# Pairwise field products on eight cores: own lists of 54.5 pairs on 13 fields, with columns read from a table through registers

## Chip, cores and metric

The kernel runs on the 8 cores of one Trainium2 chip. Time is the device time of the slowest core in microseconds (us); lower is better. The cores exchange nothing. Each has its own inputs, its own outputs and the same program.

## What is computed

There are 30 fields, each a 512 x 128 matrix (batch by dimension), and one 128 x 128 weight for each of the 435 pairs of fields, all in f32:

```python
pairs = np.array(list(combinations(range(30), 2)))   # 435
v_i = feature_emb[:, idx_i]                          # (512, 435, 128)
v_j = feature_emb[:, idx_j]
proj = jnp.einsum('bpd,ped->bpe', v_i, W)            # W: (435, 128, 128)
return proj * v_j
```

## The kernel before

All data lie transposed, with the dimension on the 128 partitions and the batch along a row. A field is 512 columns, a weight 128 columns, and a column of 128 partitions in f32 is 512 B. One step t works off one pair (i, j). TensorE (PE) multiplies `weight(t)` with field i into PSUM bank t modulo 8; for f32 the trace shows each such product as two LDWEIGHTS and two MATMUL records. VectorE (DVE) multiplies that bank with field j and writes 512 columns of `results`.

Every core runs the same list `PAIRS`: 57 steps on 14 slots. `FIELDS_OF_CORE` says which fields lie in the slots of each core, so the slot's columns are constants in the program. The lists cover all pairs but one, and some pairs twice or not at all usefully (a pair of two equal slots or in the wrong order counts for nothing). The remaining pair, `SHARED_PAIR`, is cut into 64 rows for each core: a last, short step with its own weight and two pieces of fields.

The order of work:

- SP issues 13 loads one after the other (line 123), without waiting. A load k brings the weights of some steps and one or two fields, as one block of memory with contiguous rows. Load 0 holds field 0 and the weight of step 0; load 1 holds fields 1 and 2 and two weights; load 3 is the fourth and holds the weights of steps 6 to 9.
- SP then issues 15 stores (line 137): 14 of 4 steps each (1024 KB), and one of step 56 with the shared piece (288 KB). Each waits until DVE has finished its steps (`multiplied`). All loads and stores go through SP's queue, in order.
- PE waits for DVE's zeroing of a tile, runs 6 products of zeros as a warm-up (line 144), then the steps. Before the first step of a load it waits for that load, and before step t of 8 or more it waits for DVE to have finished step t - 8, whose bank it writes over. Where both waits stand, one is a separate instruction (line 152).
- DVE waits for field j where it is used first, then for `projected`, and multiplies (line 167; line 171 for the short last step).

Of the kernel before, what the change touches and what calls it, by code (L numbers as in the profile page):

```python
# [4 lines left out]

F32 = mybir.dt.float32
ALU = mybir.AluOpType

FIELDS = 30
BATCH = 512  # L10
DIM = 128
CORES = 8
BANKS = 8

PAIRS = (
# [13 lines left out]
)  # L31

FIELDS_OF_CORE = (
# [8 lines left out]
)  # L42

SHARED_PAIR = (4, 5)
SHARED_ROWS = BATCH // CORES

STEPS = len(PAIRS)
SLOTS = len(FIELDS_OF_CORE[0])  # L50

LOADS = (
    ((0,), 1), ((1, 2), 2), ((3,), 3), ((4,), 4), ((5,), 4), ((6,), 5), ((7,), 6),
    ((8,), 4), ((9,), 5), ((10,), 5), ((11,), 6), ((12,), 6), ((13,), 6),
)
STORES = (4,) * 14 + (1,)

FIRST_MULTIPLIES = {j: t for t, (i, j) in reversed(list(enumerate(PAIRS)))}  # L60

WARM_UP = 6

# [1 line left out]
def starts(sizes):  # L65
    return [sum(sizes[:n]) for n in range(len(sizes))]


LOAD_STEPS = starts([n for _, n in LOADS])
STORE_START = starts(STORES)  # L70
STORE_END = [a + n for a, n in zip(STORE_START, STORES)]
assert LOAD_STEPS[-1] + LOADS[-1][1] == STORE_END[-1] == STEPS

SLOT_COL, W_COL, LOAD_COL, SLOT_LOAD, W_LOAD = {}, {}, [], {}, {}
_col = 0
for _k, (_slots, _n) in enumerate(LOADS):
    LOAD_COL.append(_col)
    for _t in range(LOAD_STEPS[_k], LOAD_STEPS[_k] + _n):  # L80
        W_COL[_t], W_LOAD[_t] = _col, _k
        _col += DIM
    for _s in _slots:
        SLOT_COL[_s], SLOT_LOAD[_s] = _col, _k
        _col += BATCH
SHARED_COL = _col
INPUT_COLS = SHARED_COL + DIM + 2 * SHARED_ROWS
LOAD_END = LOAD_COL[1:] + [INPUT_COLS]
RESULT_COLS = STEPS * BATCH + SHARED_ROWS


def build(nc, in_dram, out_dram):
    with ExitStack() as ctx:  # L93
        inputs = ctx.enter_context(nc.sbuf_tensor("inputs", [DIM, INPUT_COLS], F32))
        results = ctx.enter_context(nc.sbuf_tensor("results", [DIM, RESULT_COLS], F32))
        zeros = ctx.enter_context(nc.sbuf_tensor("zeros", [DIM, DIM], F32))
        projections = ctx.enter_context(nc.psum_tensor("projections", [DIM, BANKS * BATCH], F32))
        shared_w = inputs[:, SHARED_COL:SHARED_COL + DIM]
        shared_x_i = inputs[:, SHARED_COL + DIM:SHARED_COL + DIM + SHARED_ROWS]
        shared_x_j = inputs[:, SHARED_COL + DIM + SHARED_ROWS:INPUT_COLS]  # L100
        shared_result = results[:, STEPS * BATCH:RESULT_COLS]

        loaded = [ctx.enter_context(nc.semaphore(f"loaded_{k}")) for k in range(len(LOADS))]
        warm_up_zeroed = ctx.enter_context(nc.semaphore("warm_up_zeroed"))
        projected = ctx.enter_context(nc.semaphore("projected"))
        multiplied = ctx.enter_context(nc.semaphore("multiplied"))
        stored = ctx.enter_context(nc.semaphore("stored"))

        block = ctx.enter_context(nc.Block())

        def field(s):
            return inputs[:, SLOT_COL[s]:SLOT_COL[s] + BATCH]

        def weight(t):
            return inputs[:, W_COL[t]:W_COL[t] + DIM]

        def bank(t):
            return projections[:, (t % BANKS) * BATCH:(t % BANKS + 1) * BATCH]

        def load(engine, k):  # L120
            a, b = LOAD_COL[k], LOAD_END[k]
            block_of = in_dram[DIM * a:DIM * b].rearrange("(p c) -> p c", p=DIM)
            engine.dma_start(inputs[:, a:b], block_of).then_inc(loaded[k], 16)  # L123

        @block.sync
        def _(sp):
            for k in range(len(LOADS)):
                load(sp, k)


            for g in range(len(STORES)):
                last = g == len(STORES) - 1
                a = STORE_START[g] * BATCH
                b = RESULT_COLS if last else STORE_END[g] * BATCH
                sp.wait_ge(multiplied, STEPS + 1 if last else STORE_END[g])
                block_of = out_dram[DIM * a:DIM * b].rearrange("(p c) -> p c", p=DIM)
                sp.dma_start(block_of, results[:, a:b]).then_inc(stored, 16)
            sp.wait_ge(stored, 16 * len(STORES))

        @block.tensor  # L140
        def _(pe):
            pe.wait_ge(warm_up_zeroed, 1)
            for n in range(WARM_UP):
                pe.matmul(bank(BANKS - 1)[:, 0:DIM], zeros[:, :], zeros[:, :], start=True, stop=True)  # L144

            for t, (i, j) in enumerate(PAIRS):

                assert SLOT_LOAD[i] <= W_LOAD[t]
                if t in LOAD_STEPS:
                    pe.wait_ge(loaded[W_LOAD[t]], 16)  # L150
                if t >= BANKS:
                    pe.wait_ge(multiplied, t - BANKS + 1)
                pe.matmul(bank(t), weight(t), field(i), start=True, stop=True).then_inc(projected, 1)  # L153

            pe.wait_ge(multiplied, STEPS - BANKS + 1)
            pe.matmul(bank(STEPS)[:, 0:SHARED_ROWS], shared_w, shared_x_i,  # L156
                      start=True, stop=True).then_inc(projected, 1)

        @block.vector
        def _(dve):  # L160
            dve.memset(zeros[:, :], 0.0).then_inc(warm_up_zeroed, 1)  # L161

            for t, (i, j) in enumerate(PAIRS):
                if t == FIRST_MULTIPLIES[j]:
                    dve.wait_ge(loaded[SLOT_LOAD[j]], 16)
                dve.wait_ge(projected, t + 1)
                dve.tensor_tensor(results[:, t * BATCH:(t + 1) * BATCH], bank(t), field(j),  # L167
                                  ALU.mult).then_inc(multiplied, 1)

            dve.wait_ge(projected, STEPS + 1)  # L170
            dve.tensor_tensor(shared_result, bank(STEPS)[:, 0:SHARED_ROWS], shared_x_j,  # L171
                              ALU.mult).then_inc(multiplied, 1)


# [48 lines left out]
```

## Time and profile before

| | |
|---|---|
| time, median of 3 runs | 73.33 us (73.31 to 73.97) |
| the profiled execution's own time | 73.04 us |
| its span, slowest core (7) | 71.3 us |
| spans of all cores | 69.5 to 71.3 us |
| PE busy in core 7 | 63.6 us (89%) |
| DVE busy in core 7 | 39.7 us (56%) |
| bytes read and written by core 7 | 7.54 and 14.97 MB |

The span runs from the first to the last instruction of a core. The time is 1.7 us longer than the span of the slowest core: what lies around the program. The profiled execution is 0.3 us under the median. "Busy" of PE is modelled from pipelined matmuls. A granted clock of 1.00 is 2.4 GHz, 0.50 is 1.2 GHz.

### The profile page before, as it was taken

How to read it: one execution, taken by the hardware profiler on the slowest of the kernel's cores; microseconds unless marked ns; L12 is line 12 of the kernel's file. 1: busy time of each engine (PE TensorE's matmuls, PEld its weight loads, DVE VectorE, ACT ScalarE, POOL GpSimd, SP SyncE). 2: the span in 40 equal slices, each digit the busy share in tenths (PEclk: the TensorE clock that was granted, in tenths of full speed). 3: DMA queues.
4: the chain of work that ended last, by engine and by line, in shares of the span. 5: the costliest groups of instructions: out<-in, count | busy, mean ns of one | idle time of the engine just before them, and what ended most of it. 6: DMA issues, size and time to landing. Idle time of an engine off the chain costs nothing.

```text
span 71.3 us, 391 instructions; the slowest of 8 cores (69.5 to 71.3 us)
## 1 busy us (share of the span) xinstructions
PE 63.6 (89%) x128; PEld 28.3 (40%) x128; DVE 39.7 (56%) x59; POOL 0.2 (0%) x4
## 2 busy tenths in 40 slices
PE   4981799999999999999999999999999999999400
PEld 4930443444343443444434434344343443434100
DVE  0000345888667657656756755765765675676600
POOL 1000000000000000000000000000000000000000
PEclk9999857999888888888888888888888888888885
DMA  0998999999999999999999999999999989477394
GB/s 0 227 239 211 298 317 324 300 296 333 343 327 364 321 416 438 432 359 349 354 354 354 359 345 331 349 372 349 363 340 345 340 299 386 170 299 290 166 423 166
DMA packets 4034, 22.54 MB, mean 316 GB/s; under 512 B 448, under 2 KB 448, under 8 KB 2240
## 3 DMA queue, kind: packets, MB, share of 16 engines
q1 hardware_dynamic: 4032, 22.51, 91.2%
q14 instruction: 1, 0.01, 0.1%
q8 instruction: 1, 0.02, 0.1%
HBM read 7.54 MB, written 14.97 MB: 316 GB/s over the span
## 4 chain that ended last, share of the span: by engine, by line
PE 83%; DMA 9%; DVE 1%; SPq 1%; issue 0%; DVEq 0%
PE projections L153 83%; DMA inputs<-in_dram 9%; DVE results L167 1%; SPq L123 1%; DVEq L93 0%
## 5 line engine op out<-in xcount | busy, mean ns | idle before, releaser
L153 PE MATMUL projections<-inputs 128*128 128x512 f32 x114 | 60.5, 701 | 2.1 <-DMA inputs<-in_dram 2.1
L167 DVE TENSOR_TENSOR results<-projections,inputs 128x512 f32<-128x512 f32 x57 | 39.4, 692 | 26.8 <-PE projections L153 20.1
L153 PEld LDWEIGHTS projections<-inputs 128*128 128x128 f32 x114 | 25.3, 223 | 36.6 <-issue 32.7
L144 PE MATMUL projections<-zeros 128*128 128x128 f32 x12 | 2.9, 434 | 1.0 <-DVE zeros L161 1.0
L144 PEld LDWEIGHTS projections<-zeros 128*128 128x128 f32 x12 | 2.6, 329 | 1.0 <-DVE zeros L161 1.0
L156 PEld LDWEIGHTS projections<-inputs 128*128 128x128 f32 x2 | 0.4, 223 | 0.6 <-issue 0.6
L161 DVE MEMSET zeros<- 128x128 f32 x1 | 0.2, 165 | 0.8 <-PEq L203 0.8
L156 PE MATMUL projections<-inputs 128*128 128x64 f32 x2 | 0.4, 274 | 0.0
L171 DVE TENSOR_TENSOR results<-projections,inputs 128x64 f32<-128x64 f32 x1 | 0.2, 215 | 0.0
L203 POOL MEMSET const-bfloat16-1.0<- 128x1 bf16 x1 | 0.1, 101 | 0.0
L203 POOL MEMSET const-uint8-127<- 128x1 uint8 x1 | 0.1, 101 | 0.0
L203 POOL MEMSET const-float32-0.0<- 128x1 f32 x1 | 0.1, 98 | 0.2 <-issue 0.2
L203 POOL MEMSET const-float32-1.0<- 128x1 f32 x1 | 0.1, 98 | 0.0
## 6 DMA issues: line engine op xcount, KB each, us to landing
out_dram<-results SPq DMA_DIRECT2D x14, 1024.0 KB, 11.4
inputs<-in_dram SPq DMA_DIRECT2D x4, 640.0 KB, 15.3
inputs<-in_dram SPq DMA_DIRECT2D x3, 576.0 KB, 15.4
inputs<-in_dram SPq DMA_DIRECT2D x3, 512.0 KB, 10.1
inputs<-in_dram SPq DMA_DIRECT2D x1, 768.0 KB, 19.3
inputs<-in_dram SPq DMA_DIRECT2D x1, 448.0 KB, 7.4
inputs<-in_dram SPq DMA_DIRECT2D x1, 320.0 KB, 3.4
out_dram<-results SPq DMA_DIRECT2D x1, 288.0 KB, 3.5
```

Of the source, the lines that this page charges most:

```text
L123: engine.dma_start(inputs[:, a:b], block_of).then_inc(loaded[k], 16)
L144: pe.matmul(bank(BANKS - 1)[:, 0:DIM], zeros[:, :], zeros[:, :], start=True, stop=True)
L153: pe.matmul(bank(t), weight(t), field(i), start=True, stop=True).then_inc(projected, 1)
L156: pe.matmul(bank(STEPS)[:, 0:SHARED_ROWS], shared_w, shared_x_i, start=True, stop=True).then_inc(projected, 1)
L161: dve.memset(zeros[:, :], 0.0).then_inc(warm_up_zeroed, 1)
L167: dve.tensor_tensor(results[:, t * BATCH:(t + 1) * BATCH], bank(t), field(j), ALU.mult).then_inc(multiplied, 1)
L171: dve.tensor_tensor(shared_result, bank(STEPS)[:, 0:SHARED_ROWS], shared_x_j, ALU.mult).then_inc(multiplied, 1)
L203: nc = bacc.Bacc("TRN2", target_bir_lowering=False, num_devices=CORES)
```

## The change

Each core gets its own list: 13 fields (`FIELDS_OF_CORE`), and for each slot the earlier slots that it is paired with (`PARTNERS_OF_CORE`, in hexadecimal). That makes 54 whole pairs. A 55th step is half a pair: 256 of its 512 rows, the other half being another core's (`HALF_OF_CORE`); its two fields are among the 13, so it brings only a weight. `SHARED_PAIR` and its pieces are gone.

The program is still one for all cores. What differs, namely which columns PE and DVE read, stands in a table of 110 int32 numbers (55 for PE, then 55 for DVE), which ScalarE's queue loads into one partition. PE and DVE each wait for the table, read 14 numbers into registers before their first step, and read further blocks before steps 7, 21 and 35 (14, 14 and 13 numbers). The field operand of each matmul and each multiplication then takes its start column from a register; weight, bank and result columns stay constants.

There are 12 loads in place of 13, and 14 stores: 13 of 4 steps, and one of 2 steps and the half step (640 KB). DVE now waits for loads at the same steps as PE.

```diff
-SHARED_PAIR = (4, 5)
-SHARED_ROWS = BATCH // CORES
 LOADS = (
-    ((0,), 1), ((1, 2), 2), ((3,), 3), ((4,), 4), ((5,), 4), ((6,), 5), ((7,), 6),
-    ((8,), 4), ((9,), 5), ((10,), 5), ((11,), 6), ((12,), 6), ((13,), 6),
+    ((0,), 1), ((1, 2), 2), ((3,), 3), ((4,), 3), ((5,), 4), ((6,), 5), ((7,), 5),
+    ((8,), 6), ((9,), 6), ((10,), 7), ((11,), 5), ((12,), 7),
 )
-STORES = (4,) * 14 + (1,)
+STORES = (4,) * 13 + (2,)
+READ = 14

+        def columns(engine, first, n):
+            _, got = nc.values_load_multi_w_load_instructions(
+                table[0:1, first:first + n], engines=(engine,), min_val=0, max_val=INPUT_COLS - BATCH,
+                skip_runtime_bounds_check_because=IN_RANGE)
+            return list(got)

+        @block.scalar
+        def _(act):
+            act.dma_start(table[:, :], table_dram[:, :]).then_inc(table_loaded, 16)

         @block.tensor
...
-            for t, (i, j) in enumerate(PAIRS):
-                assert SLOT_LOAD[i] <= W_LOAD[t]
+            pe.wait_ge(table_loaded, 16)
+            column = columns(mybir.EngineType.PE, 0, READ)
+            for t in range(STEPS):
+                if len(column) == t + READ // 2 and len(column) < STEPS + 1:
+                    column += columns(mybir.EngineType.PE, len(column), min(READ, STEPS + 1 - len(column)))
                 if t in LOAD_STEPS:
-                    pe.wait_ge(loaded[W_LOAD[t]], 16)
+                    pe.wait_ge(loaded[LOAD_STEPS.index(t)], 16)
                 if t >= BANKS:
                     pe.wait_ge(multiplied, t - BANKS + 1)
-                pe.matmul(bank(t), weight(t), field(i), start=True, stop=True).then_inc(projected, 1)
+                pe.matmul(bank(t), weight(t), inputs[:, bass.ds(column[t], BATCH)],
+                          start=True, stop=True).then_inc(projected, 1)

             pe.wait_ge(multiplied, STEPS - BANKS + 1)
-            pe.matmul(bank(STEPS)[:, 0:SHARED_ROWS], shared_w, shared_x_i,
+            pe.matmul(bank(STEPS)[:, 0:HALF], weight(STEPS), inputs[:, bass.ds(column[STEPS], HALF)],
                       start=True, stop=True).then_inc(projected, 1)

         @block.vector
...
+            dve.wait_ge(table_loaded, 16)
+            column = columns(mybir.EngineType.DVE, STEPS + 1, READ)
+            for t in range(STEPS):
+                if len(column) == t + READ // 2 and len(column) < STEPS + 1:
+                    column += columns(mybir.EngineType.DVE, STEPS + 1 + len(column),
+                                      min(READ, STEPS + 1 - len(column)))
+                if t in LOAD_STEPS:
+                    dve.wait_ge(loaded[max(LOAD_STEPS.index(t), 1)], 16)
                 dve.wait_ge(projected, t + 1)
-                dve.tensor_tensor(results[:, t * BATCH:(t + 1) * BATCH], bank(t), field(j),
-                                  ALU.mult).then_inc(multiplied, 1)
+                dve.tensor_tensor(results[:, t * BATCH:(t + 1) * BATCH], bank(t),
+                                  inputs[:, bass.ds(column[t], BATCH)], ALU.mult).then_inc(multiplied, 1)
```

## Rows read from the trace of the kernel before

**Rows 1.** the page: span, PEclk and DMA in 40 slices, HBM bytes
```profile
span 71.3 us, 391 instructions; the slowest of 8 cores (69.5 to 71.3 us)
...
PEclk9999857999888888888888888888888888888885
DMA  0998999999999999999999999999999989477394
...
HBM read 7.54 MB, written 14.97 MB: 316 GB/s over the span
```

**Rows 2.** the page's groups: count, busy us, mean ns, idle before, releaser
```profile
L153 PE MATMUL projections<-inputs 128*128 128x512 f32 x114 | 60.5, 701 | 2.1 <-DMA inputs<-in_dram 2.1
L167 DVE TENSOR_TENSOR results<-projections,inputs 128x512 f32<-128x512 f32 x57 | 39.4, 692 | 26.8 <-PE projections L153 20.1
...
L171 DVE TENSOR_TENSOR results<-projections,inputs 128x64 f32<-128x64 f32 x1 | 0.2, 215 | 0.0
```

**Rows 3.** the cores: span and mean granted clock
```profile
core 0: 70.5 us, clock 0.833
core 1: 70.1 us, clock 0.839
...
core 7: 71.3 us, clock 0.827
```

**Rows 4.** timeline of core 7's start: start us, duration us, engine, line
```profile
4.18 1.47 PE L153 MATMUL projections<-inputs 128*128 128x512 f32 x2 [0.20 <-DMA inputs<-in_dram]
...
7.53 12.79 PE L153 MATMUL projections<-inputs 128*128 128x512 f32 x24 [1.89 <-DMA inputs<-in_dram]
...
10.61 0.69 DVE L167 TENSOR_TENSOR results<-projections,inputs 128x512 f32<-128x512 f32 x1 [0.95 <-PE projections L153]
...
12.18 1.48 DVE L167 TENSOR_TENSOR results<-projections,inputs 128x512 f32<-128x512 f32 x2 [0.87 <-PE projections L153]
```

**Rows 5.** core 7's loads issued at 0.7 and 2.1: size, landing us
```profile
inputs<-in_dram SPq DMA_DIRECT2D x1, 320.0 KB, 3.4
...
inputs<-in_dram SPq DMA_DIRECT2D x1, 512.0 KB, 9.2
```

**Rows 6.** PE's separate wait at line 152, core 7, 11.2 to 11.5
```profile
L152 PEldq EVENT_SEMAPHORE  x1: 51/51/51, 11.3 to 11.3; - x1
```

**Rows 7.** stretches of core 7: length; busy by engine; clock, DMA share, GB/s
```profile
8.30:11.70 3.40, 3.40 (x5) 1.33 (x4) 1.38 (x2) 0.00 (x0) 0.50 0.98 312
11.70:17.30 5.60, 5.60 (x14) 2.47 (x13) 4.20 (x7) 0.00 (x0) 1.00 0.99 307
17.30:66.00 48.70, 48.70 (x94) 20.64 (x93) 32.27 (x47) 0.00 (x0) 0.81 0.96 346
```

**Rows 8.** timeline of core 7's end
```profile
65.52 0.69 DVE L167 TENSOR_TENSOR results<-projections,inputs 128x512 f32<-128x512 f32 x1 [0.36 <-PE projections L153]
...
66.35 0.37 PE L156 MATMUL projections<-inputs 128*128 128x64 f32 x2
...
66.57 0.69 DVE L167 TENSOR_TENSOR results<-projections,inputs 128x512 f32<-128x512 f32 x1 [0.36 <-PE projections L153]
67.17 0.21 DVE L171 TENSOR_TENSOR results<-projections,inputs 128x64 f32<-128x64 f32 x1
```

**Rows 9.** PE's piece of the chain in core 1, then core 7
```profile
7.52 57.85 PE projections L153 x112
...
7.53 59.01 PE projections L153 x112
```

**Rows 10.** core 7's stores issued at 62.1, 66.2, 67.4: size, landing us
```profile
out_dram<-results SPq DMA_DIRECT2D x1, 1024.0 KB, 3.9
...
out_dram<-results SPq DMA_DIRECT2D x1, 1024.0 KB, 4.2
...
out_dram<-results SPq DMA_DIRECT2D x1, 288.0 KB, 3.5
```

**Rows 11.** one stretch of core 0, columns as in Rows 7
```profile
14.70:64.30 49.60, 49.60 (x97) 21.08 (x95) 32.65 (x48) 0.00 (x0) 0.81 0.99 350
```

More of the change, by code:

```diff
@@ L6 @@
 F32 = mybir.dt.float32
+I32 = mybir.dt.int32
 ALU = mybir.AluOpType
@@ L10 @@
 BATCH = 512
+HALF = BATCH // 2
 DIM = 128
@@ L79 @@
     LOAD_COL.append(_col)
-    for _t in range(LOAD_STEPS[_k], LOAD_STEPS[_k] + _n):
-        W_COL[_t], W_LOAD[_t] = _col, _k
+    _last = _k == len(LOADS) - 1
+    for _t in range(LOAD_STEPS[_k], LOAD_STEPS[_k] + _n + _last):
+        W_COL[_t] = _col
         _col += DIM
@@ L85, with steps_of, build @@
         _col += BATCH
-SHARED_COL = _col
-INPUT_COLS = SHARED_COL + DIM + 2 * SHARED_ROWS
+INPUT_COLS = _col
 LOAD_END = LOAD_COL[1:] + [INPUT_COLS]
-RESULT_COLS = STEPS * BATCH + SHARED_ROWS
-def build(nc, in_dram, out_dram):
+RESULT_COLS = STEPS * BATCH + HALF
+TABLE = 2 * (STEPS + 1)
+READ = 14
+IN_RANGE = "the table holds columns of whole fields of this tensor"
+def steps_of(core):
+    fields = FIELDS_OF_CORE[core]
+    found = []
+    for n, partners in enumerate(PARTNERS_OF_CORE[core].split(), 1):
+        for m in (int(x, 16) for x in partners):
+            found.append((m, n) if fields[m] < fields[n] else (n, m))
+    assert len(found) == STEPS
+    for t, (i, j) in enumerate(found):
+        load = max(k for k, first in enumerate(LOAD_STEPS) if first <= t)
+        assert SLOT_LOAD[i] <= load and SLOT_LOAD[j] <= max(load, 1)
+    return found
+def build(nc, in_dram, table_dram, out_dram):
     with ExitStack() as ctx:
@@ L95, in build @@
         results = ctx.enter_context(nc.sbuf_tensor("results", [DIM, RESULT_COLS], F32))
+        table = ctx.enter_context(nc.sbuf_tensor("table", [1, TABLE], I32))
         zeros = ctx.enter_context(nc.sbuf_tensor("zeros", [DIM, DIM], F32))
         projections = ctx.enter_context(nc.psum_tensor("projections", [DIM, BANKS * BATCH], F32))
[L98 to L101, printed above, removed]
         loaded = [ctx.enter_context(nc.semaphore(f"loaded_{k}")) for k in range(len(LOADS))]
+        table_loaded = ctx.enter_context(nc.semaphore("table_loaded"))
         warm_up_zeroed = ctx.enter_context(nc.semaphore("warm_up_zeroed"))
@@ L109, in build @@
         block = ctx.enter_context(nc.Block())
-        def field(s):
-            return inputs[:, SLOT_COL[s]:SLOT_COL[s] + BATCH]
         def weight(t):
@@ L118, in bank @@
             return projections[:, (t % BANKS) * BATCH:(t % BANKS + 1) * BATCH]
[L120 to L123, printed above, removed]
+        def columns(engine, first, n):
[3 more added lines that the diff above has]
+            return list(got)
         @block.sync
@@ L127, in _ @@
             for k in range(len(LOADS)):
-                load(sp, k)
+                a, b = LOAD_COL[k], LOAD_END[k]
+                block_of = in_dram[DIM * a:DIM * b].rearrange("(p c) -> p c", p=DIM)
+                sp.dma_start(inputs[:, a:b], block_of).then_inc(loaded[k], 16)
             for g in range(len(STORES)):
@@ L161, in _ @@
             dve.memset(zeros[:, :], 0.0).then_inc(warm_up_zeroed, 1)
-            for t, (i, j) in enumerate(PAIRS):
-                if t == FIRST_MULTIPLIES[j]:
-                    dve.wait_ge(loaded[SLOT_LOAD[j]], 16)
+            dve.wait_ge(table_loaded, 16)
[6 more added lines that the diff above has]
+                    dve.wait_ge(loaded[max(LOAD_STEPS.index(t), 1)], 16)
                 dve.wait_ge(projected, t + 1)
-                dve.tensor_tensor(results[:, t * BATCH:(t + 1) * BATCH], bank(t), field(j),
-                                  ALU.mult).then_inc(multiplied, 1)
+                dve.tensor_tensor(results[:, t * BATCH:(t + 1) * BATCH], bank(t),
+                                  inputs[:, bass.ds(column[t], BATCH)], ALU.mult).then_inc(multiplied, 1)
             dve.wait_ge(projected, STEPS + 1)
-            dve.tensor_tensor(shared_result, bank(STEPS)[:, 0:SHARED_ROWS], shared_x_j,
-                              ALU.mult).then_inc(multiplied, 1)
+            dve.tensor_tensor(results[:, STEPS * BATCH:RESULT_COLS], bank(STEPS)[:, 0:HALF],
+                              inputs[:, bass.ds(column[STEPS], HALF)], ALU.mult).then_inc(multiplied, 1)
 def kernel(r_feature_emb, L0_rec_W):
@@ L183 @@
             pair_index[(i, j)] = len(pair_index)
-    pairs_of_core = [[pair_index.get((fields[i], fields[j])) for i, j in PAIRS] for fields in FIELDS_OF_CORE]
-    shared_pair = pair_index[SHARED_PAIR]
-    assert {p for pairs in pairs_of_core for p in pairs} | {shared_pair} >= set(pair_index.values())
     xt = np.asarray(r_feature_emb).transpose(2, 1, 0)
     wt = np.asarray(L0_rec_W).transpose(2, 0, 1)
-    in_maps = []
-    for core, (fields, pairs) in enumerate(zip(FIELDS_OF_CORE, pairs_of_core)):
-        rows = slice(core * SHARED_ROWS, (core + 1) * SHARED_ROWS)
+    in_maps, pairs_of_core = [], []
@@ L194 @@
+    for core, fields in enumerate(FIELDS_OF_CORE):
+        steps = steps_of(core)
+        half_i, half_j, half = HALF_OF_CORE[core]
+        pairs = [pair_index[(fields[i], fields[j])] for i, j in steps]
+        pairs.append(pair_index[(half_i, half_j)])
+        pairs_of_core.append(pairs)
+        table = [SLOT_COL[i] for i, _ in steps] + [SLOT_COL[fields.index(half_i)] + half * HALF]
+        table += [SLOT_COL[j] for _, j in steps] + [SLOT_COL[fields.index(half_j)] + half * HALF]
         blocks = []
@@ L195 @@
         for k, (slots, n) in enumerate(LOADS):
-            parts = [wt[:, pairs[t] or 0] for t in range(LOAD_STEPS[k], LOAD_STEPS[k] + n)]
+            last = k == len(LOADS) - 1
+            parts = [wt[:, pairs[t]] for t in range(LOAD_STEPS[k], LOAD_STEPS[k] + n + last)]
             parts += [xt[:, fields[s]] for s in slots]
-            if k == len(LOADS) - 1:
-                parts += [wt[:, shared_pair], *(xt[:, f, rows] for f in SHARED_PAIR)]
             blocks.append(np.concatenate(parts, axis=1).reshape(-1))
-        in_maps.append({"in_dram": np.concatenate(blocks)})
+        in_maps.append({"in_dram": np.concatenate(blocks), "table_dram": np.array([table], np.int32)})
@@ L203 @@
+    covered = {p for pairs in pairs_of_core for p in pairs[:STEPS]}
+    halves = {(pairs[STEPS], HALF_OF_CORE[core][2]) for core, pairs in enumerate(pairs_of_core)}
+    assert all(p in covered or {(p, 0), (p, 1)} <= halves for p in pair_index.values())
     nc = bacc.Bacc("TRN2", target_bir_lowering=False, num_devices=CORES)
     in_dram = nc.dram_tensor("in_dram", (DIM * INPUT_COLS,), F32, kind="ExternalInput").ap()
+    table_dram = nc.dram_tensor("table_dram", (1, TABLE), I32, kind="ExternalInput").ap()
@@ L216 @@
             got[:, a:b] = flat[DIM * a:DIM * b].reshape(DIM, b - a)
-        for t, p in enumerate(pairs):
-            if p is not None:
-                out[:, p, :] = got[:, t * BATCH:(t + 1) * BATCH].T
-        rows = slice(core * SHARED_ROWS, (core + 1) * SHARED_ROWS)
-        out[rows, shared_pair, :] = got[:, STEPS * BATCH:].T
+        for t in range(STEPS):
+            out[:, pairs[t], :] = got[:, t * BATCH:(t + 1) * BATCH].T
+        half = HALF_OF_CORE[core][2]
+        out[half * HALF:(half + 1) * HALF, pairs[STEPS], :] = got[:, STEPS * BATCH:].T
     return out
```

17 lines of the change are left out of this document (10 added, 7 removed), and 37 rows, old and new, of tables (FIELDS_OF_CORE, PAIRS, PARTNERS_OF_CORE).

## The prediction

> **What bounds the kernel now.** I read the page first: its slices show DMA at 9 tenths or more for three quarters of the span, and falling at the end [rows 1], so both PE and DMA are candidates. The spans of the cores come next: they lie within 2 us of each other, 71.3 us in core 7 and 70.5 in core 0 [rows 3]. Then the chain of waits: in core 7 it is PE's matmuls from 7.53 us on for 59.01 us [rows 9], and the groups show that PE was held up by DMA for only 2.1 us in all, while DVE idled 20.1 us waiting for PE [rows 2]. So after the first two loads nothing but PE's own pace counts up to the last product. The timeline of the end gives that pace: DVE multiplications start 1.05 us apart (65.52, 66.57) [rows 8], at a granted clock of 0.81, between the two levels [rows 7]. DVE needs 0.69 us of each 1.05 [rows 2], so 0.36 is spare.
>
> DMA is a close second. In core 7 its share is 0.96 from 17.3 to 66 us [rows 7], and in core 0 0.99 up to the end of PE's work [rows 11]. Core 0 finishes PE's work earlier (64.3), yet its span is 70.5 [rows 3]: there the backlog of stores sets the end. A change that only made PE faster would be given back; this one takes away from both.
>
> **Steps removed.** 57 full steps become 54: 3 x 1.05 = 3.15 us off PE's path. The last short step grows from 64 to 256 columns. DVE takes 215 ns for 64 columns and 692 for 512 [rows 2], 1.065 ns a column, so 0.42 us for 256: +0.2. PE's two short matmuls took 0.37 us [rows 8] and become about half of a step, 0.53; that stays under the multiplication before it, from which DVE goes straight on (66.57 + 0.69 against 66.35 + 0.53 in the old timing); a bank wait isn't in the way. I put the growth at 0.3 with the wake-up of that last product. DVE's end, and the issue of the last store, move from 67.4 to 64.6 us: -2.8.
>
> **Bytes removed.** 13 fields and 55 weights are 13696 columns in place of 14720 (7.01 MB for 7.54), and 27904 result columns replace 29248 (14.29 MB for 14.97): 21.30 MB for 22.51, -5.4% [rows 1]. In core 0, with DMA at 0.99, the stream of about 68 us shrinks by 3.6 us, more than PE's 2.8. So DMA doesn't take over as the bound.
>
> **The tail.** The last store is 640 KB, not 288. In core 7 a 1024 KB store issued at 62.1 landed in 3.9 us and the 288 KB one in 3.5 [rows 10]; between them 640 KB is 3.7, +0.2. The store of steps 48 to 51 is issued at 62.1 as now, and lands at 66.0. That leaves 2.3 us for the 640 KB up to 64.6 + 3.7 = 68.3; the last two stores of now, 1.34 MB, went by in 4.6 us (66.2 to 67.4 + 3.5), 0.29 MB a us, so 640 KB need 2.3 us even at that rate.
>
> **The table's landing.** PE and DVE now wait for a DMA from ScalarE's queue. The trace has none of that queue; the nearest row is the first load, 3.4 us from issue to landing for 320 KB [rows 5]. From about 0.8 us it is there by 4.2 at the latest, as late as step 0 starts today (4.18 [rows 4]). I take 4.2. Whether its issue holds SP's loads up lies between 0 and 0.4 us; SP's one load fewer makes up for it later, and for load 1 I take 0, since it is one small transfer beside full queues.
>
> **Reading the registers.** No row shows a register being read. From below: each number costs what a sequencer-only wait costs on PE, 51 ns [rows 6], so 14 x 51 = 0.7 us a block. From above: a block costs a whole DMA round trip, 3.4 us [rows 5]. I take 2.0 us a block: nearer the upper row in kind, since the engine must wait for memory to answer, but without the 320 KB.
> The Trainium skill ("Runtime: NRT & Kernel Launch", "Instruction fetch mechanics") speaks against this change: a register load is about 200 ns for each register, "even for bulk", because it is a round trip. By that a block would be 2.8 us and PE's 55 numbers 11 us, nearly four times the gain, if none of it were hidden; no row here shows such a load. Its 2.8 lies inside my bounds and would make the first block 0.8 us dearer than I take it.
>
> *First block.* In core 7 it ends at 4.2 + 2.0 = 6.2. Step 0 took 1.47 us [rows 4], to 7.7; step 1 starts at 7.53 with its data. Late by 0.2 (0 with 0.7 us a block, 1.5 with 3.4). DVE reads its block at the same time and needs it only after step 0. On a core whose load 1 lands at 6.9, PE is later by 0.8, but such cores (core 0) end on DMA.
>
> *Block before step 7.* What counts is how far PE's sequencer runs ahead of its array. The separate wait of step 10 was carried out at 11.3 us [rows 6], just as DVE finished step 2 (10.61 + 0.69) [rows 4], while the array was in step 3 (DVE starts on step 3 only at 12.18), over six steps behind. So instructions queue up, and the sequencer is held by the bank wait alone. The block before step 7 comes behind the wait of step 6, load 3, which lands at 2.1 + 9.2 = 11.3 [rows 5], about 0.2 earlier with its smaller size. The block ends at 13.1. The array has finished step 3 when DVE starts on it at 12.18 [rows 4]; at clock 1.00, 14 matmuls were in 5.6 us [rows 7], 0.8 us a step, so it reaches step 7 at about 14.5. Hidden, even at 3.4. On a core that isn't slow at the start, the array is there at 12.1 to 13 and may idle for 0 to 2 us; cores like that end at 70.1 to 70.5 [rows 3], so 0.8 to 1.2 of it is free.
>
> *Blocks before steps 21 and 35 on PE.* The lead is then some 7 steps less one multiplication, over 5 us. Against 3.4: hidden. If the cover were gone, each costs its full 2.0.
>
> *DVE's blocks.* What is queued behind each is DVE's next multiplication, and behind that PE's step eight later and a store. The bank slack is 7 x 1.05 - 0.69 = 6.6 us, and 3.4 is used at worst; 0.36 us a step is made up, so 3.4 us are gone after 10 steps of the 14 between blocks. The stores that come late meet DMA's backlog. Zero; the last block, before step 35, is 19 steps from the end.
>
> **Addresses from registers.** Each product and multiplication may need a few sequencer instructions to form its address. At 51 ns [rows 6] and, say, four for a step, 0.2 us beside 1.05 us of array work with a lead of several steps: hidden, at zero. DVE's stand between two multiplications with 0.36 spare. After the last product they add at most 0.1.
>
> **Sum.** Span 71.3 - 2.8 + 0.2 (last store) + 0.2 (first block) = 68.9 us; with the 1.7 around the span 70.6, against this execution's 73.04. The median lies 0.3 higher: 70.9; I say 70.8, as some of the +0.2s may be hidden.
>
> **Rivals.**
> *The clock at the start.* Core 7 had 0.50 (1.2 GHz) from 8.3 to 11.7 us [rows 7], after PE had idled 1.9 us before step 1 [rows 4]; core 1, starting at the same time, didn't, and its PE piece is 57.85 us against 59.01 [rows 9]. One such low stretch costs 1.2 us. If step 0 starts at 6.2, PE idles over 2 us between warm-up and step 0 in place of the gap behind it. For it: the gap is longer. Against: it ends in back-to-back work from step 0 on. If the low stretch comes twice or longer, or the first block takes 3.4: 70.8 + 1.2 = 72.0. If it vanishes everywhere, 69.6.
> *The blocks are not covered (the slower side).* If PE's sequencer can't read registers while matmuls are queued, each of the three later blocks stops the array for its full length. 3 x 2.0 = 6 us: 76.8; with 0.7 us a block 72.9, with 3.4 81. It decides from 2.5 / 3 = 0.8 us a block. For it: the trace has no instruction of this kind. Against: the wait at 11.3 us, a sequencer instruction, ran with six steps queued [rows 6].
> *The pace per step.* If operands from registers stop the queueing, so that address work and start lie between matmuls, each step grows: 4 x 51 ns is 0.2 us, 54 steps give 11 us, so 82; it decides at 0.05 us a step. Against it is the same lead.
> *PE is faster but DMA doesn't follow:* with the DMA stream 5.4% shorter this ends no later than the forecast; only if its rate fell by 3% would it come to 71.8.
>
> **Chances.** Forecast (69.9 to 71.6) 0.57; clock or first block dearer, or DMA (71.6 to 72.6) 0.15; low stretch gone (under 69.9) 0.06; blocks uncovered 0.15, of which 0.06 at 72.6 to 74.1; pace 0.07. A run tells about 1% from no change here. Faster by over 1% (under 72.6): 0.78. Within 1%: 0.06. Slower: 0.16. The range runs from 69.4 to 73.2: below it, 0.03; above, nearly all of the slower side and a little of the same, 0.17.
>
> **What would show it.** The register reads at 4 to 6 us and their length; the array's start of step 1 near 7.5 in core 7; no idle of PE at steps 7, 21, 35; DVE late there and recovered within 10 steps; starts of DVE still 1.05 us apart; 21.3 MB; last store issued near 64.8. The prediction is wrong if PE idles at a block, if matmuls lie more than 1.05 us a step apart, or if step 0 comes after 7 us.

## The result and the profile after

| | before | after |
|---|---|---|
| median | 73.65 us (4 runs, 73.31 to 74.19) | 72.0 us (4 runs, 71.7 to 73.51) |
| profiled execution | 73.04 us | 71.76 us |
| slowest core's span | 71.3 us (core 7) | 70.0 us (core 5) |

The ratio of after to before is 0.973, 95% interval 0.9666 to 0.9793: faster, by 1.65 us between the medians. The prediction had 70.8 against 73.33, a gain of 2.5 us, with a range of 69.4 to 73.2. The sign and the range held. The way there did not: several steps failed, and the gain itself was not there on two other chips. Some executions are longer, with the cores of one die at a lower clock; the medians here count all executions, the ratios only the others.

First the page after: span, four rows of the 40 slices and the bytes (answering to [rows 1]), two groups (to [rows 2]).

```profile
span 70.0 us, 493 instructions; the slowest of 8 cores (64.3 to 70.0 us)
...
PE   4986859759999999999349996029999999999300
...
PEclk9999999999999999999995599995599999999985
DMA  0899999999999999999999999991390858585994
GB/s 3 266 286 212 279 279 323 319 355 304 333 321 359 360 431 436 417 379 342 351 337 337 347 370 347 337 337 52 150 431 19 356 244 361 239 361 239 375 412 187
...
HBM read 7.01 MB, written 14.29 MB: 304 GB/s over the span
...
L177 PE MATMUL projections<-inputs 128*128 x108 | 52.2, 641 | 8.8 <-issue 4.7
L198 DVE TENSOR_TENSOR results<-projections,inputs 128x512 f32<-128x512 f32 x54 | 36.0, 689 | 28.9 <-PE projections L177 14.8
...
out_dram<-results SPq DMA_DIRECT2D x1, 640.0 KB, 3.4
```

The bytes are as computed, 21.30 MB, and the last store lands in 3.4 us (I had 3.7). The rest looks different: the clock is at 1.00 (2.4 GHz) and not at 0.81; PE has two holes, near 34 and near 45 us; and DMA, which stayed at 8 or 9 tenths up to 60 us in the kernel before, is nearly empty in two or three slices behind the second hole. The cores (to [rows 3]) have come apart:

```profile
core 0: 64.3 us, clock 0.975
core 1: 69.5 us, clock 0.938
...
core 5: 70.0 us, clock 0.934
```

The start of core 5 is as it was (timeline: start us, duration, engine, line; idle time before it in brackets; answering to [rows 4]):

```profile
4.27 2.03 PE L177 MATMUL projections<-inputs 128*128 x2 [0.29 <-DMA inputs<-in_dram]
...
7.21 1.98 PE L177 MATMUL projections<-inputs 128*128 x4 [0.91 <-DMA inputs<-in_dram]
```

The same timeline from 26 to 50 us shows what made the holes.

```profile
25.53 8.32 PE L177 MATMUL projections<-inputs 128*128 x19
...
27.12 0.69 DVE L198 TENSOR_TENSOR results<-projections,inputs 128x512 f32<-128x512 f32 x1 [0.17 <-PE projections L177]
35.02 8.04 DVE L198 TENSOR_TENSOR results<-projections,inputs 128x512 f32<-128x512 f32 x13 [7.21 <-issue]
35.98 7.11 PE L177 MATMUL projections<-inputs 128*128 x12 [2.13 <-DVE results L198]
43.22 0.69 DVE L198 TENSOR_TENSOR results<-projections,inputs 128x512 f32<-128x512 f32 x1 [0.17 <-PE projections L177]
46.70 4.11 PE L177 MATMUL projections<-inputs 128*128 x5 [3.62 <-issue]
48.62 0.69 DVE L198 TENSOR_TENSOR results<-projections,inputs 128x512 f32<-128x512 f32 x1 [4.71 <-PE projections L177]
```

DVE stands still for 7.21 us before step 21, where it reads 14 registers; PE runs out of free banks and waits 2.13 us. Then PE waits 3.62 us before step 35; the profile calls this "issue", as it shows nothing that PE waited for. The instructions of the line that reads, in core 5 (duration in ns as min/median/max; first and last start):

```profile
L136 DVEq TENSOR_LOAD <-table x4: 3192/3904/7730, 2.0 to 43.2; - x4
L136 PEldq TENSOR_LOAD <-table x4: 1527/2458/7597, 2.0 to 38.9; - x4
```

A block takes from 1.5 to 7.7 us. PE's last one, of 13 numbers, takes 7.60 us from 38.9 to 46.5, just before step 35 starts at 46.70: it is longer than the lead that PE's sequencer has. While no product comes, no store can be issued. Stretches of core 5, then of core 0 (columns as in [rows 7]):

```profile
46.00:50.00 4.00, 3.29 (x5) 1.38 (x6) 0.69 (x1) 0.00 (x0) 0.64 0.35 123
50.00:64.00 14.00, 14.00 (x34) 6.19 (x33) 10.99 (x16) 0.00 (x0) 0.98 0.73 300
```

```profile
46.00:50.00 4.00, 4.00 (x11) 1.85 (x10) 3.50 (x7) 0.00 (x0) 1.00 1.00 389
```

Core 5's DMA share falls to 0.35 for 4 us: its backlog is eaten up, and 2.6 us of DMA time are lost. From then on (0.73) DMA follows PE. Core 0, whose last block on PE took 3.3 us, keeps its DMA at 1.00 through the same stretch, and finishes 5.7 us earlier; at 389 GB/s it may also have used what its idle neighbours left, which no run shows. The wait for banks alone did no such harm: PE waited for banks for 0.7 us in core 0 and 1.3 us in core 3 and never for "issue", and these cores ended at 64.3 and 66.3 us.

### The profile page after: what moved, and what is told of

Read it like the earlier page. It is cut to its first block, busy times and chain, and to the rows that moved or that the text cites. A ratio compares the mean times of both kernels' runs of the same rounds, so it can differ in the third digit from the quotient of the medians.

```text
span 70.0 us, 493 instructions; the slowest of 8 cores (64.3 to 70.0 us)
## 1 busy us (share of the span) xinstructions
PE 55.6 (79%) x122; PEld 24.4 (35%) x122; DVE 36.4 (52%) x56; POOL 0.2 (0%) x4
## 3 DMA queue, kind: packets, MB, share of 16 engines
q1 hardware_dynamic: 3744, 21.30, 85.4%
## 4 chain that ended last, share of the span: by engine, by line
PE 59%; DMA 12%; DVEq 11%; issue 7%; DVE 4%; SPq 1%
PE projections L177 59%; DMA inputs<-in_dram 12%; DVEq L136 10%; DVE results L198 4%; SPq L146 1%; DVEq L112 1%; DVEq L198 0%
## 5 line engine op out<-in xcount | busy, mean ns | idle before, releaser
L177 PE MATMUL projections<-inputs 128*128 x108 | 52.2, 641 | 8.8 <-issue 4.7
L198 DVE TENSOR_TENSOR results<-projections,inputs 128x512 f32<-128x512 f32 x54 | 36.0, 689 | 28.9 <-PE projections L177 14.8
L177 PEld LDWEIGHTS projections<-inputs 128*128 128x128 f32 x108 | 21.4, 203 | 39.1 <-issue 39.1
L181 PE MATMUL projections<-inputs 128*128 x2 | 0.6, 379 | 0.0
L181 PEld LDWEIGHTS projections<-inputs 128*128 128x128 f32 x2 | 0.4, 190 | 0.5 <-issue 0.5
```

The source lines that it names most:

```text
L177: pe.matmul(bank(t), weight(t), inputs[:, bass.ds(column[t], BATCH)], start=True, stop=True).then_inc(projected, 1)
L181: pe.matmul(bank(STEPS)[:, 0:HALF], weight(STEPS), inputs[:, bass.ds(column[STEPS], HALF)], start=True, stop=True).then_inc(projected, 1)
```

## The experiments

Twelve experiments ran, in three groups. Each group had its own chip and its own runs of the kernel before: 73.81 us (first group), 74.51 (second), 74.43 (third). A kernel is compared with those.

**First group: what is the registers' part, what the lists'.** `no_regs` is the changed kernel with constant columns. Each core then reads core 0's columns, so the other cores' products are of other fields; bytes and steps are those of the change. The table is still loaded, and only ScalarE's queue waits for it.

```diff
-            column = columns(mybir.EngineType.PE, 0, READ)
+            column = [SLOT_COL[i] for i, _ in steps_of(0)] + [SLOT_COL[3]]
...
-            column = columns(mybir.EngineType.DVE, STEPS + 1, READ)
+            column = [SLOT_COL[j] for _, j in steps_of(0)] + [SLOT_COL[5]]
```

> The changed kernel with constant columns: every core uses core 0's columns, so the products of the other cores are of other fields; table loaded and never read. Theory A (operands from registers, or the reads, are what keeps TensorE's clock at 1.00): the clock falls back to 0.81 after about 15 us, steps are 1.05 us apart, no idle of PE over 1 us; time 70.0 to 70.8 us. Theory B (the shorter lists or the other order of products keep the clock up): clock 1.00, steps 0.86 us, DMA is the bound, 65.5 to 67 us.

Measured: 71.29 us (4 runs, 70.84 to 72.03), ratio 0.9649 (0.9555 to 0.9743). Its page: span, PE, clock and DMA by slices.

```profile
span 69.1 us, 376 instructions; the slowest of 8 cores (66.5 to 69.1 us)
...
PE   3959999999999999999999999999999100000000
...
PEclk9999999999999999999999999999999975555555
DMA  0999999999999999999999999999999999998410
```

Theory A fell: without a register read or a register operand the clock stays at 1.00. PE is done by 56 us, and DMA stays at 9 tenths until 62 us. DMA sets this time. Theory B has no case either. In this group the kernel before, too, had a mean clock of 0.90 to 0.93 over its cores in each of 13 runs (0.83 to 0.85 in the first profile) and took 73.81 us all the same. So the higher clock came with this group's chip and not with the kernel; which chip ran the first two profiles is not known. The size expected under B, 65.5 to 67 us, was too low by 4: I had taken core 0's 64.3 us for what DMA can do in all cores at once.

`before_regs`: the kernel before, with its columns from registers.

```diff
-                pe.matmul(bank(t), weight(t), field(i), start=True, stop=True)
+                pe.matmul(bank(t), weight(t), inputs[:, bass.ds(column[t], BATCH)], start=True, stop=True)
```

(and likewise for DVE, with the reads in blocks of 14)

> The kernel before with its own 57 steps, but all columns from a table through registers, in blocks of 14. Theory A: clock 1.00 for most of the run, stalls of 2 to 5 us at the third and fourth block as in the changed kernel, and so about 74 to 76 us, or 1 to 2 us over the kernel before. Theory B: clock 0.81 and the same stalls: 77 to 80 us.

Measured: 74.97 us (11 runs, 73.58 to 78.22) against 73.81, ratio 1.0036 (0.9988 to 1.0084). So the registers cost this kernel between nothing and a good 1 us. The stalls of Theory A came (in the profiled execution, 76.65 us, PE waited 2.7 us for banks and 4.6 us for "issue"), but the clock that it tied to the registers was there without them.

`pe_static`: the changed kernel, PE's columns constant (other cores' products of other fields), DVE's from registers.

```diff
-            pe.wait_ge(table_loaded, 16)
-            column = columns(mybir.EngineType.PE, 0, READ)
+            column = [SLOT_COL[i] for i, _ in steps_of(0)] + [SLOT_COL[3]]
```

> The changed kernel with PE's columns constant (core 0's; other cores' products are of other fields), DVE's still from registers. If the operand of the matmul in a register keeps the clock up: 0.81 here. If gaps that the reads make keep it up: still near 1.00, as DVE's blocks still hold up the banks. PE's own read before step 35 (3.3 to 7.6 us long) is gone, so PE's idle of about 4 us near 40 us goes; if that read was what made it, the slow cores win 3 to 4 us unless the clock falls.

Measured: 70.98 us (70.26 to 71.52), ratio 0.9569 (0.9475 to 0.9662). That is no worse than without any register: DVE's reads alone, up to 8 us long, cost nothing that can be seen on this chip. In core 5 DVE's longest block took 8.0 us and PE waited 2.3 us for banks, and this core ended at 67.1 us, 2 us before the slowest. The idle of PE before step 35 was gone. The clock was 1.00 in six cores and 0.81 in two.

`read4`: blocks of 4 numbers, read two steps ahead.

```diff
-READ = 14
+READ = 4
```

> The changed kernel with blocks of 4 registers in place of 14, read two steps ahead. If a read costs by the register (0.11 to 0.55 us each), a block is 0.4 to 2.2 us, PE's lead covers each, DVE falls behind by less at a time, and no PE gap is over 2 us: 67 to 69.5 us at clock 1.00. If each block has a large fixed cost of 1.5 us or more, DVE becomes the bound: over 74 us. If gaps are what keeps the clock up, the clock falls to 0.81 here: 70 to 72 us.

Measured: 70.85 us (4 runs, 70.42 to 73.98), ratio 0.9582 (0.9495 to 0.9669). The reads of core 3, the slowest, and DMA:

```profile
L136 DVEq TENSOR_LOAD <-table x14: 780/1006/2031, 2.4 to 52.1; - x14
L136 PEldq TENSOR_LOAD <-table x14: 334/346/807, 2.4 to 46.0; - x14
```

```profile
span 68.8 us, 513 instructions; the slowest of 8 cores (66.4 to 68.8 us)
...
DMA  0795999999999999999999999999999999999520
```

Twenty-eight reads, and all are hidden: in no core did PE wait for "issue" or for a bank. DMA never runs empty before the end, and the time is that of the kernel without registers. From 12 to 50 us the clock was 1.00 in every core with no holes in PE's work, so "gaps keep the clock up" fell too. The time itself was above the 67 to 69.5 us expected.

**Second group: is DMA the bound before as well.** `before_again` is the kernel before as it stands.

> The kernel before, unchanged, for a second profile on the chip that the other kernels of this call run on. If TensorE's clock in the first profile (0.81 from 15 us on) is a property of the kernel, it is 0.81 again and PE works until 66 us. If it is a matter of the chip and the execution, and DMA alone sets the time: clock 1.00, PE done by about 57 to 60 us, DMA busy until the end, and all the same 73.3 to 74 us.

Measured: 73.62 us (4 runs, 73.18 to 74.46), at a clock between 0.82 and 0.88. This chip, a different one, holds TensorE below its upper level, as that of the first profile did:

```profile
PE   4990799999999999999999999999999999999400
...
PEclk9999758998888888888888888888888888888885
DMA  0989999999999999999999999999999959367394
```

Taken alone, this would fit a clock that belongs to the kernel; the first group's 13 runs speak against it. So the same program takes 73.8 us on the first group's chip (mean clock 0.92), and 73.6 us (74.5 in this group's seven other runs) on this one (0.85). `before_half_pe` takes away PE's work instead: from step 8 on each product covers 256 columns, and the rest of the bank is old data.

```diff
-                pe.matmul(bank(t), weight(t), field(i), start=True, stop=True).then_inc(projected, 1)
+                n = BATCH if t < BANKS else BATCH // 2
+                pe.matmul(bank(t)[:, 0:n], weight(t), field(i)[:, 0:n],
+                          start=True, stop=True).then_inc(projected, 1)
```

> The kernel before with all its loads, multiplications and stores, but from step 8 on each product covers only 256 of the 512 columns (the rest of the bank is old data): PE's work is nearly halved. If DMA sets the end: the same time as the kernel before within 1%. If PE's pace sets it, as the prediction said: DVE becomes the bound at 0.75 us a step and the time falls by over 10 us, or at least to where DMA ends.

Measured: 73.09 us (four runs, 73.08 to 73.12), 0.5 us under `before_again` and 1.4 us under the median of the group's other runs. Its page, and two stretches of its slowest core:

```profile
span 71.3 us, 391 instructions; the slowest of 8 cores (69.4 to 71.3 us)
...
PE   4993789999999999999999700000000000000000
...
DMA  0999999999999999999999999999999999999930
```

```profile
12.00:42.00 30.00, 28.63 (x106) 20.38 (x104) 29.50 (x50) 0.00 (x0) 0.90 1.01 352
42.00:66.00 24.00, 0.00 (x0) 0.00 (x0) 2.46 (x5) 0.00 (x0) 0.54 1.02 351
```

PE is idle after 42 us and the span is 71.3 us, the same number as in the first profile of the kernel before. DMA moves 351 GB/s to the end. That settles it: DMA alone needs about 71 us of span for 22.51 MB, and PE at 0.81 comes out level with it. PE's pace can cost this kernel some tenths of a microsecond, up to 1.4 in the median, but not set its time.

`after_again`, the changed kernel, on this chip:

> The changed kernel, unchanged, beside the others of this call. If DMA sets the time and the register reads of 5 to 8 us take part of the gain away on the cores where they are long: 71.5 to 72.5 us, over 0.5 us more than with blocks of 4 (70.85 us).

Measured: 74.21 us (4 runs, 73.89 to 75.05), against 73.62 for `before_again` and 74.51 for the group's other runs of the kernel before: here the change brings nothing, or is slightly slower. I had expected 71.5 to 72.5.

`read4_act_stores`: blocks of 4, and the stores (with their waits) on ScalarE's queue.

```diff
-                sp.wait_ge(multiplied, STEPS + 1 if last else STORE_END[g])
-                sp.dma_start(block_of, results[:, a:b]).then_inc(stored, 16)
+                act.wait_ge(multiplied, STEPS + 1 if last else STORE_END[g])
+                act.dma_start(block_of, results[:, a:b]).then_inc(stored, 16)
```

> The changed kernel with blocks of 4 registers, and the stores issued by ScalarE's queue, so that they don't stand behind all the loads in SP's. The profile has 300 GB/s while only loads move, 430 while both do and 345 while only stores do. If the order of bytes matters so, the mixed stretch becomes longer and the time falls by 2 to 5 us, to 66 to 69 us. If only the sum of bytes counts: 70.4 to 71.2 us as before. If the loads come late for PE, it gets slower than 71.5.

Measured: 71.51 us (6 runs, 70.46 to 72.97). The 420 GB/s of the mixed stretch were not had for longer: core 0 moved 319 GB/s from 24 to 30 us and 366 from 30 to 50, where `read4` had 419 and 347. The 66 to 69 us expected of a longer mixed stretch did not come. Nothing is gained against blocks of 4 with one queue, which took 70.85 and 71.24 us on the two other chips and was not run on this one.

**Third group: the reads.** This chip, too, grants 0.81 to 0.83 for long stretches (18 to 33 us in every core of `after_third`). `after_third` and `read4_again` are the two kernels side by side, with 5 rounds.

> The changed kernel, unchanged, on one chip with the same kernel in blocks of 4. If the long reads (5 to 8 us) let the stores come late and DMA run empty, and DMA is the bound: 1 to 3 us slower than blocks of 4, with slices of DMA near 0 between 40 and 50 us. On a chip that holds TensorE at 0.81: 74.0 to 74.5; on one that doesn't: 71.7 to 72.3.

> Blocks of 4 registers, as run before on another chip. If DMA sets its time, it is the same at either clock: 70.4 to 71.5 us, with DMA at 0.97 or more from 12 to 60 us.

Measured: 74.46 us (6 runs, 73.5 to 74.66) and 71.24 us (8 runs, 70.54 to 72.8), against 74.43 (73.29 to 75.06) for the kernel before. The changed kernel gains nothing on this chip; with READ = 4 it gains 3.2 us between the medians, but 1.9 us (71.5 against 73.39) if only the executions are taken that a ratio counts, and of the kernel before that is a single one. Every execution of blocks of 4 was below every one of the kernel before. Slices of `after_third`, then of `read4_again`:

```profile
span 72.8 us, 493 instructions; the slowest of 8 cores (65.8 to 72.8 us)
...
PE   4986999999999999999999900299999999999500
...
PEclk9999999999888888889999986555688999888886
DMA  0997899999999999999979999601913939590992
```

```profile
span 69.0 us, 513 instructions; the slowest of 8 cores (65.4 to 69.0 us)
...
PEclk9999856998888888888888888888888888888855
DMA  0797999999999999999999999998979277580994
```

In `after_third` the hole of PE (5.1 us in all for "issue") is followed by DMA at 0 to 1 tenths, and the clock falls to half in it. Behind it PE works without a pause and DMA only follows it:

```profile
50.00:66.00 16.00, 16.00 (x32) 6.73 (x31) 10.58 (x16) 0.00 (x0) 0.84 0.64 262
```

With the pace of the lower clock the lost time isn't made up: PE's last product comes at 67.6 us, against 64.8 in the first profile after. `read4_again` has no hole; PE at 0.81 ends so late that DMA has slack behind 50 us (a share of 0.67 from 50 to 60 us, where I had expected 0.97), and it still ends at 69.0.

`read28` reads 28 numbers first and 27 before step 14 (`READ = 28`).

> The changed kernel with blocks of 28 and 27 numbers in place of 14: only one later block, before step 14, at about 16 to 22 us. If a read costs by the register, DVE's first block takes 6.8 us and ends at 9, 1.5 us late, and the later one 6.2 us or more; PE's 27 take 3 to 7 us against a lead of 5.7. PE's gap moves to about 20 us, while loads still fill DMA and a late store costs nothing: 70.5 to 72 us. If the number of registers a block decides, whatever the place, it is the slowest, over 74 us.

Measured: 74.64 us (4 runs, 73.84 to 75.97). The reads of its slowest core:

```profile
L136 DVEq TENSOR_LOAD <-table x2: 6487/8510/10532, 2.3 to 24.1; - x2
L136 PEldq TENSOR_LOAD <-table x2: 2069/2222/2374, 2.3 to 17.2; - x2
```

I expected 70.5 to 72. DVE's first block is 6.49 us, as expected by the register; but the second began at 24.1, ran into the stores and took 10.5, more than the banks can bridge: PE waited 3.3 us for banks, never for "issue", and DMA fell to 1 tenth. So a block that is long enough costs time on DVE, too. (This core also had a stretch at half clock from 7 to 15 us; what that cost is open.) PE's two blocks took 2.07 and 2.37 us where I had expected 3 to 7: PE's time doesn't go by the number of registers.

`late_stores` holds every store back until the last multiplication.

```diff
-                sp.wait_ge(multiplied, STEPS + 1 if last else STORE_END[g])
+                sp.wait_ge(multiplied, STEPS + 1)
```

> The changed kernel, but every store waits for the last multiplication, so that during the reads only loads move (until about 26 us), then nothing. If it is the stores' traffic that makes the reads at 28 and 40 us long, DVE's reads there take 3.2 us and PE's 1.4 to 3.4 us, as at 2 to 24 us. If they are long whatever DMA does, they stay at 4 to 8 us. The time itself is longer, 100 us or so, as 14.3 MB are stored after the work.

Measured: 105.23 us, as it must, and in its slowest core:

```profile
L136 DVEq TENSOR_LOAD <-table x4: 2946/3174/3439, 2.3 to 42.0; - x4
L136 PEldq TENSOR_LOAD <-table x4: 1354/2322/3361, 2.3 to 36.1; - x4
```

Without stores in flight no block of 14 takes over 3.44 us, in any core, whether loads move or nothing does. With them it takes up to 7.7 (8.0 in `pe_static`). It is the stores' traffic that makes the reads long. (Not each time: DVE's last block in core 0 of the changed kernel took 3.1 us from 40.2, with stores in flight. What decides this stays open. Why PE's blocks come in two lengths, 1.35 to 1.5 and 3.1 to 3.4 us, even here, stays open.)

## Why the prediction was right and wrong

- **"Nothing but PE's own pace counts": wrong,** and with it "DMA doesn't take over as the bound": it was the bound already. I took the small wait of PE for DMA (2.1 us, [rows 2]) as proof that PE bounds the kernel. It shows that PE isn't held up by loads; it says nothing of whether the last store waits for PE. With PE's work nearly halved the time fell by 0.5 us (1.4 against the other seven runs). DMA's 0.96 to 0.99 [rows 7, 11] was the bound, and PE came out level with it by the clock that its chip granted.
- **The clock as a given: wrong.** The pace of 1.05 us a step [rows 8] held for the clock of that profile. In the profile after, steps are 0.86 us apart. Since DMA is the bound, the faster clock gave nothing to the kernel before. It did decide how much the change could give: at 1.00 PE is done some 10 us before DMA (`no_regs`), so that its holes cost only part of the gain; at 0.81 it has next to nothing in hand, and the kernel ends on PE (`after_third`).
- **The size of what is removed: near, but for the wrong reason.** The sum took -2.8 us from PE's path. The term of the engine that was the bound was DMA's, -3.6, and this measured -2.5 us without registers (73.81 to 71.29), and -3.0 and -3.2 with reads of 4. That the two terms lie so close is luck.
- **The table's landing and the first block: harmless, as said.** The table was there by 2.0 us, not 4.2; PE's first block took 1.5 us, DVE's 3.4. Step 0 started at 4.27 and step 1 with its data at 7.21: cost 0, not 0.2.
- **"A block costs 2.0 us, 3.4 at most": wrong,** and this is the term that failed the sum. 1.5 to 7.7 us were measured. My upper bound, the round trip of the first DMA, when nothing else moved, left out that the reads compete with the traffic. The Trainium skill ("Runtime: NRT & Kernel Launch", "Instruction fetch mechanics") gives about 200 ns a register, even for bulk, where the runtime loads registers from HBM; here, from SBUF, DVE took 3.4 / 14 = 0.24 us with no store in flight, PE 0.11 in its first block, and beside stores DVE took 0.55 and PE 0.58 at worst (7.73 / 14 and 7.60 / 13).
- **The cover of PE's blocks: right in kind, too small in size.** The sequencer does run several steps ahead: PE's second and third block (3.4 and 1.5 us in core 5) left at most 1.1 us, before step 7. The fourth, of 7.6 us, left 3.62.
- **DVE's blocks "zero": wrong in the cover, right in the cost on a chip at 1.00.** 7.7 us are more than the bank slack, which is 7 x 0.86 - 0.69 = 5.3 us at clock 1.00 and not my 6.6. PE lost 2.1 us before step 29. But DMA still had its backlog then, and `pe_static`, with DVE's blocks alone, lost no time.
- **"Stores that come late meet DMA's backlog": right until 45 us, wrong after.** There was still a backlog behind the hole near 34 us (DMA at 9 tenths), and none behind the one near 45: 2.6 us lost of the engine that had been the bound.
- **Addresses: right.** PE's steps stay 0.86 us apart at clock 1.00 with them, the full pace of that clock.
- **The rival "blocks not covered"** named the right instruction with the wrong mechanism: the queue does run ahead, the reads are longer than it. It happened in part: of PE's three later blocks the last held it up by 3.62 us, the first by 1.1. On two chips that was enough for 74.2 and 74.5 us, within the 72.9 to 76.8 that I gave it. The low stretch of the clock came as well, at half clock behind each hole (37 to 40 and 47 to 51 us in core 5), not at the start.
- **The rival on DMA's rate: its 71.8 has no working.** Core 0's span of 70.5 [rows 3] less 3.6, and 3% of some 64 us more, is 68.8, which is about 70.8 as a time.

The forecast of -2.5 against -1.65 us is therefore a sum of a gain that was nearly met and a cost put at 0.2. That cost was some 0.9 to 1.3 us on a chip at 1.00 (an estimate: the 2.5 and 3.0 us without it, less 1.65, from different chips), and about the whole gain on two chips at 0.81. That 72.0 us lies inside the range is in part luck with the chip: the same kernel took 74.2 and 74.5 us on these two, above the 73.2 at which the range ends.

## A version that beats both

READ = 4, one number changed: 70.85 us against 73.81 for the kernel before, ratio 0.9582 (0.9495 to 0.9669), on a chip at 1.00, and 71.24 against 74.43 on one at 0.81, where the changed kernel took 74.46. On the first of these chips the changed kernel itself was not run.

## What to carry to other kernels

An engine that is busy to the end and hardly waits isn't shown to be the bound when DMA is at 0.96 beside it: halve its work, or find the core that ends on its stores. A block of register reads is longer beside stores, and on DVE by the register (3.2 us for 14, 6.5 for 28), so read a few numbers at a time, each block shorter than the lead that the queue and the banks give. Where a transfer queue is the bound, a stall of the engine that feeds it is free only while a backlog is left.

## What the runs showed of the hardware

- The kernel before was granted 0.83 to 0.85 in its first profile, 0.85 to 0.86 (mean over the cores) in the second and third group, and 0.90 to 0.93 in every run of the first group. The Trainium skill ("TensorE: Matmul & The Clock Gate", "Part 1: The HAM clock gate") describes a current limit that grants 13/16 of the clock. 0.81 is that number, and the traces of `before_again` (0.81 from 20 to 60 us in cores 0 to 3) and `after_third` agree; on the chip of the first group, with the same eight cores at work, it hardly showed: in `no_regs` every core had 0.99 or 1.00 from 12 to 55 us.
- A read of 14 registers from SBUF took 3.2 to 3.4 us on DVE while loads were written to SBUF, and 3.1 to 8.0 us while results were read from it for stores. Blocks of 4 took 0.8 to 2.0 us on DVE and 0.33 to 0.8 us on PE in the slowest core of `read4`.
- DMA moved about 420 GB/s a core for some 6 us where the last loads overlapped with the first stores (24 to 30 us in `read4`), but 319 from 24 to 30 us and 366 from 30 to 50 us in core 0 of `read4_act_stores`, which spread the mixing out and gained nothing.
